# A gated state-space layer: the first tile in another order, the second tile's affine step on ScalarE and GpSimd

### What is the reference?

```python
xr, gate = jnp.split(x @ W_in.T, 2, axis=-1)          # 512 -> 2 x 1024
xr = xr + t_emb[:, None, :]
xc = silu(causal_conv(xr, W_conv, taps=4) + b_conv)
xn = layernorm(xc) * ln_g + ln_b
Bm, Cm, dt = jnp.split(xn @ W_xproj.T, 3, axis=-1)    # 16 each
dt = jnp.tanh(dt @ W_dt.T + b_dt) * 0.01
Ad = 1.0 + dt * -jnp.tanh(A_log)
Bd = Bm * jnp.minimum(norm(xn), 1.0)
def step(h, inputs):
    ad, bd, xt, ct = inputs
    h = jnp.clip(h * ad[:, :, None] + bd[:, :, None] * xt[:, None, :], -10.0, 10.0)
    return h, jnp.einsum('bd,bdh->bh', ct, h)
y = ys + D * xn
return x + y * silu(gate) @ W_out.T
```

### What was edited?

- Affine step of tile 1 (`xn[1]`): two passes of VectorE (`affine_second`) become one of ScalarE (`normalise(1)`) and two of GpSimd (`affine(1)`).
- Spreading of tile 1's rows (`expand`): from VectorE to GpSimd.
- Output weights: low part 1 goes behind `first_low_part` and `low_gate_x(0)` on GpSimd, low part 2 behind `convolve(3, 1)`; ScalarE makes high parts 2 and 3 later; the load of part 3 goes behind the transfers of `stack_first(1)`.
- TensorE: the four blocks of input product (1, 2) and (1, 3) each stand one place earlier, and `turn_coefs(1)` stands before `spread(0, 5)`.
- VectorE: `output_coefs(1)` one place earlier.

```diff
@@ SyncE
-            for i in range(2):
-                sp.wait_ge(wo_low, i + 1)
-                load_out(i + 2)
+            sp.wait_ge(wo_low, 1)
+            load_out(2)
             for T in range(TILES):
...
                 if U < TILES:
                     stack_first(U)
                 if T == 0:
+                    sp.wait_ge(wo_low, 2)
+                    load_out(3)
                     load_chunk(2)
@@ TensorE
             spread(0, 0)
+            input_blocks(1, 2, 0)
             spread(0, 1)
             project_sum(1)
-            input_blocks(1, 2, 0)
+            input_blocks(1, 2, 1)
             spread(0, 2)
             contract(0, 0)
-            input_blocks(1, 2, 1)
+            input_blocks(1, 3, 0)
             spread(0, 3)
-            input_blocks(1, 3, 0)
+            input_blocks(1, 3, 1)
             spread(0, 4)
             contract(0, 1)
-            input_blocks(1, 3, 1)
+            turn_coefs(1)
             spread(0, 5)
-            turn_coefs(1)
             gate(0, 0, KD, 0)
@@ ScalarE
             high_wo(0)
+            normalise(1)
+            high_wo(1)
             scale_last(2, 1)
-            high_wo(1)
             scale_taps(2, 1)
             square(1)
             high_part(1)
             finish_rows(1)
             high_gate_x(0)
-            high_wo(2)
             scale_last(3, 1)
             scale_taps(3, 1)
-            high_wo(3)
+            high_wo(2)
             high_coefs(1)
             silu_gate(0, 0)
             copy_coefs(1)
             silu_tile(2)
+            high_wo(3)
             silu_gate(1, 0)
@@ GpSimd
             def affine(U):
                 p = U % 2
-                pool.wait_ge(xhat_done, U - 1)
+                pool.wait_ge(xhat_done, U)
                 nc.gpsimd.tensor_tensor(xn[p][:], xn[p][:], grow[:], ALU.mult).then_inc(aff_step, 1)
                 pool.wait_ge(aff_step, U + 1)
                 nc.gpsimd.tensor_tensor(xn[p][:], xn[p][:], brow[:], ALU.add).then_inc(xn_done, 1)
@@
             def expand(U):
                 pool.wait_ge(rows_done, 2 * (U + 1))
-                pool.wait_ge(*read_out("sm", U - 1))
+                if U == 1:
+                    pool.wait_ge(first_low, 1)
+                else:
+                    pool.wait_ge(*read_out("sm", U - 1))
@@
             low_wg(3)
+            affine(1)
             low_wo(0)
-            low_wo(1)
             norm(1)
+            expand(1)
             first_low_part()
             low_gate_x(0)
+            low_wo(1)
             convolve(2, 1)
+            convolve(3, 1)
             low_wo(2)
-            convolve(3, 1)
             low_wo(3)
             pool.wait_ge(wo_low, 4)
             skip_term(1)
@@ VectorE
-            def expand_second():
...
-            def affine_second():
...
-                nc.vector.scalar_tensor_tensor(xn[1][:], xn[1][:], nmean[:], grow[:], ALU.add, ALU.mult).then_inc(aff_step, 1)
...
-                nc.vector.scalar_tensor_tensor(xn[1][:], xn[1][:], rstd[:], brow[:], ALU.mult, ALU.add).then_inc(xn_done, 1)
@@
-                if m == 2:
-                    affine_second()
-                if m == 3:
-                    expand_second()
                 if m == 4:
                     decays(1)
+                    output_coefs(1)
                 if m == 5:
-                    output_coefs(1)
                     limits(1)
                     input_coefs(1)
```

More of the change, by code:

```diff
@@ L1598, in convolve_part @@
                     keep_last(1, 1)
-            def affine_second():
-                dve.wait_ge(mean_done, 2)
-                dve.wait_ge(ssq_done, 2)
-                nc.vector.scalar_tensor_tensor(xn[1][:], xn[1][:], nmean[:], grow[:], ALU.add, ALU.mult).then_inc(aff_step, 1)
-                dve.wait_ge(aff_step, 2)
-                dve.wait_ge(rstd_done, 2)
-                nc.vector.scalar_tensor_tensor(xn[1][:], xn[1][:], rstd[:], brow[:], ALU.mult, ALU.add).then_inc(xn_done, 1)
             nc.vector.memset(expo[:, 0:1], -0.5)
```

### What did one profiled run look like?

The page is one execution under the profiler, slowest core; times in us unless marked ns, Lnnn a source line. Parts: engine busy times, 40 slices in busy tenths (PEclk is TensorE's granted clock), DMA queues, the critical chain, the costliest instruction groups (busy, mean ns, idle before and its releaser), DMA issues.

```text
span 603.4 us, 11124 instructions; the slowest of 8 cores (596.8 to 603.4 us)
## 1 busy us (share of the span) xinstructions
PE 569.5 (94%) x3672; PEld 357.3 (59%) x3672; DVE 457.3 (76%) x742; ACT 353.2 (59%) x853; POOL 433.4 (72%) x399
## 2 busy tenths in 40 slices
PE   5985899999999999999999999999999999999997
PEld 4863446566565756666565656656565655555555
DVE  3688787776868777786868777786868778888883
ACT  0456659475693848667594748657594747252301
POOL 2638397969788798968888697968889696746200
PEclk9989899999999999999999999999999999999998
DMA  7922321142321717344351625344251523121201
GB/s 196 309 74 76 118 91 59 64 169 76 142 68 61 246 67 230 124 137 172 92 188 65 224 97 173 113 140 171 82 194 64 162 76 99 56 100 60 84 1 53
DMA packets 38457, 71.98 MB, mean 119 GB/s; under 512 B 10096, under 2 KB 12016, under 8 KB 38400
## 3 DMA queue, kind: packets, MB, share of 16 engines
q1 hardware_dynamic: 38400, 71.28, 35.5%
HBM read 37.68 MB, written 8.39 MB: 76 GB/s over the span
## 4 chain that ended last, share of the span: by engine, by line
PE 74%; ACT 8%; POOL 6%; issue 6%; DVE 4%; DMA 1%; SPq 0%; DVEq 0%; ACTq 0%; POOLq 0%
PE py L675 17%; PE wb L702 14%; PE wb L616 12%; PE px L660 8%; PE wb L542 6%; PE wb L545 5%; POOL dx L1250 4%; ACT cf L1015 3%; DVE st L1495 3%; PE py L689 2%; ACT xn L929 2%; PE wb L589 2%; PE wb L645 1%; DMA win<-in_w_in 1%; ACT xn L970 1%
## 5 line engine op out<-in xcount | busy, mean ns | idle before, releaser
L1495 DVE CUSTOM_DVE_ANT_0 st<-px,st,lim 128x1024 f32<-128x1024 f32 x254 | 329.7, 1339 | 82.1 <-PE px L660 81.0
L675 PE MATMUL py<-st,lhc 128*32 128x512 f32 x1024 | 124.8, 606 | 3.3 <-issue 3.2
L1166 POOL TENSOR_TENSOR tap<-tap,later 128x512 f32<-128x512 f32 x78 | 94.1, 1207 | 4.1
L660 PE MATMUL px<-stack,cf 32*128 32x512 f32 x512 | 75.8, 495 | 8.2 <-DVE st L1495 8.1
L660 PEld LDWEIGHTS px<-stack,cf 32*128 32x128 f32 x512 | 31.3, 182 | 62.8 <-issue 29.5
L891 ACT ACTIVATE later<-wb,early_consts 128x256 f32<-128x256 f32 x156 | 64.1, 506 | 0.0
L1015 ACT ACTIVATE cf<-wb 64x512 fp32r<-64x512 f32 x64 | 38.0, 593 | 42.6 <-PE wb L645 41.4
L675 PEld LDWEIGHTS py<-st,lhc 128*32 128x32 f32 x1024 | 27.3, 110 | 59.9 <-issue 59.5
L616 PE MATMUL wb<-wg_hi,xg_hi 128*128 128x512 f32 x128 | 55.9, 437 | 3.8 <-ACT xn L970 3.0
L702 PE MATMUL wb<-wo_hi,yt_hi 128*128 128x512 f32 x120 | 52.9, 441 | 0.0
L542 PE MATMUL wb<-chunk_high,ring 128*128 128x256 f32 x256 | 52.5, 289 | 0.0
(11 more groups left out here) (187 smaller groups left out, 1070.3 us busy)
## 6 DMA issues: line engine op xcount, KB each, us to landing
stack<-xhi SPq DMA_DIRECT2D x256, 64.0 KB, 1.9
ring<-win_parts SPq DMA_DIRECT2D x32, 512.0 KB, 5.0
stack<-xn SPq DMA_DIRECT2D x224, 32.0 KB, 1.8
res<-in_xtok SPq DMA_DIRECT2D x16, 256.0 KB, 3.0
out<-res SPq DMA_DIRECT2D x15, 256.0 KB, 5.3
xt<-in_xT SPq DMA_DIRECT2D x7, 512.0 KB, 3.7
sg<-in_xgate SPq DMA_DIRECT2D x13, 256.0 KB, 2.9
st<-in_w_gate SPq DMA_DIRECT2D x4, 512.0 KB, 11.9
```

The lines of the kernel that those rows point to most:

```text
L660: mm = nc.tensor.matmul(px[g][:, h * HALF:(h + 1) * HALF], cf[rows, u, s, :], stack[rows, u, s, :], start=True, stop=True, tile_position=( ...
L675: mm = nc.tensor.matmul(py[sg_ * QROWS:(sg_ + 1) * QROWS, h * HALF:(h + 1) * HALF], lhc[T % 2][:, sg_, u, :], state(u, s, g)[:, h * HALF:( ...
L1166: nc.gpsimd.tensor_tensor(acc, acc, later[q % 2][tap - 1][:, :, :, 0:n].rearrange("p k n x -> p (k n) x"), ALU.add)\
L1495: nc.vector._custom_dve(ADD_SAT, out=state(u, s, g), in0=px[g][:], in1=before, s0=lim[T % 2][:, 0, col:col + 1], s1=lim[T % 2][:, 1, col:c ...
```

### How fast was the old version?

| | |
|---|---|
| time, median of 3 (lowest, highest) | 602.82 us (602.51, 605.38) |
| the profiled execution: time, span of its slowest core | 605.31 us, 603.4 us |
| spans of the 8 cores | 596.8 to 603.4 us |
| busy share PE, DVE, POOL, ACT | 94%, 76%, 72%, 59% |
| chain that ended last, by engine | PE 74%, ACT 8%, POOL 6%, issue 6%, DVE 4% |
| PE busy in 50 to 60, 60 to 70, 70 to 80, 80 to 90, 90 to 100 us | 5.43, 9.46, 7.37, 9.29, 9.59 us |
| POOL busy in the same stretches | 9.75, 0.72, 9.65, 9.69, 6.98 us |
| granted clock in them | 0.88, 0.78, 1.00, 1.00, 1.00 |

### Did it help?

About level: a run takes 0.26% more time than it did.

| | before | after |
|---|---|---|
| median of 14 runs each on one chip | 604.18 us | 605.29 us |
| ratio after / before, 95% interval | | 1.0026 [1.0014, 1.0037] |
| span of the slowest core, profiled execution | 603.4 us | 602.8 us |
| median span of the 8 cores, profiled execution | 600.05 us | 601.6 us |

The account below looks back on a forecast made before the run. From about 91 us TensorE is nearly full, so the start of its tile 1 work counts; GpSimd's 2.4 us added less 1.3 us slack gives 602.8 + 1.1 = 603.9 us, range 600.3 to 606.2.

Parts of the forecast that it names:

- the ring: Tile 0's loop between TensorE and VectorE, each waiting in turn; the change was to take 7.5 us off VectorE there.
- the middle of the recurrence runs 4 to 5 us earlier: Tile 0's updates around 70 us were expected 4 to 5 us earlier, with 7.5 us taken off VectorE.
- The lead does not reach the end: Into tile 1, TensorE waits for ScalarE's gate silu to free a bank; a later-loaded high part ahead eats the lead.
- The sum: GpSimd's row up to tile 1: 2.4 us added less 1.3 us slack, 1.1 us later at the gated output.
- 1.31 us of slack: Spare time in GpSimd's row of work up to tile 1 before the change, set against 2.39 us added.
- fitting into a wait: The spreading, moved to GpSimd, was to fit in the time GpSimd now waits for ScalarE.
- Up to 1 us more if the last load lands late: At the gated output, up to 1 us beyond the 1.1 us if the output weights' last load lands late.
- GpSimd can take the affine step in its idle time: GpSimd's 9.21 us free before the norm was to hold the two affine passes and one low part.
- The other side, about 600 us if the lead stays whole: Bank freed when coefficients' copies end, 3 us lead intact, GpSimd keeps up: about 600 us; faster by over 0.5% given 0.15.

### Why was the prediction right in its outcome, and which step of it failed?

The main cause of the 0.26% is the last load of the output weights. The change put it behind the twelve transfers of tile 1's low parts in SyncE's queue. In the changed kernel's trace it is issued at 81.60 us; ScalarE waits 1.91 us for it, GpSimd 2.43 us for the high part that ScalarE makes of it, and GpSimd's chain behind (low part, skip term, mean, gated output) ends with TensorE turning (transposing) the gated output 1.8 us later after the first update of tile 0 than before. With only that load moved forward, ahead of the twelve, the changed kernel took 0.9972 [0.9960, 0.9984] of the kernel before. Unmoved it took 1.0023 [1.0008, 1.0038] on a second chip of the same granted clock, and 1.0023 [1.0008, 1.0038] on the same chip with the gate's silu put ahead of the high part, an edit that moved the turn of the gated output by 0.2 us at most on the median core. So the lateness of one load is worth 0.5% and turns a gain of 0.3% into a loss.

The forecast was 1.1 us more than a time before of 602.8 us; measured were 1.1 us by the medians, 1.6 us by the ratio, on a time before of 604.2 us. That it came so near is in part luck: a cost that the forecast had in its sum was paid for, and one that it named as an extra took its place.

Point by point:

- **VectorE leaves the ring for 7.5 us less, and the middle of the recurrence runs 4 to 5 us earlier.** Right as to the middle: the ninth update starts 19.1 us after the first, before 24.2, so 5.1 us earlier. But nearly all of that arises where the spreading stood; the seventh update, behind the old place of the affine step, starts at 16.6 us, before 16.7 (medians of 8 cores), as VectorE now waits 4.03 us for TensorE there, whose input blocks the change also moved forward. A part of the 7.5 us looks like a wait for GpSimd: VectorE's spreading (each row's coefficients multiplied out to 128 x 384) took 2.50 us (70.95 to 73.45), ending 0.4 us after GpSimd's low part that began at 70.68 and ended at 73.03; on GpSimd, alone, the same spreading takes 0.84 us. The Trainium skill, in "SBUF — State Buffer", section "Who interferes with whom", says that a VectorE instruction with two SBUF inputs contends with a GpSimd instruction that reads SBUF, and that the shared port pair is an exclusive lock; the two times agree with that. No run here moved the spreading alone.
- **The lead does not reach the end, because ScalarE makes a high part of the output weights, with a later load, before the silu that frees TensorE's bank.** Right as to the event: on core 0 tile 1's first spread starts 3.2 us earlier after that first update (38.8 before, 35.6 after), and TensorE's turning of tile 2 only 0.2 us (41.57, 41.35). But this was not what set the end. With the silu put ahead of the high part that turning came 3.0 us earlier and the time stayed at 1.0023 of the kernel before: GpSimd's gated output came no sooner, and TensorE waited there.
- **The sum: 2.39 us more in GpSimd's row of work behind the norm (low part 1 of the output weights), less 1.31 us of slack, gives 1.1 us.** This step failed, though its result was near. It took for granted that the norm and what follows would not start earlier. They did: on core 0 the norm starts 18.2 us after the first update, before 20.5, so 2.3 us came back. The sum also put the spreading on GpSimd at nothing, as fitting into a wait; it took about 1.1 us between the norm and the next low part. From the norm to the point where GpSimd is ready for the last low part its row grew by 3.2 us (16.90 us, then 20.11), so it is there 0.9 us later than before, within the slack of 1.31 us. An estimate from these rows: had GpSimd not waited for the high part, its gated output would have started at 92.07 - 2.43 = 89.64 us, that is 43.5 us after the first update, or 43.9 us if ScalarE's row sums, which end at 89.54 us, had stayed where they are; before it was 44.0. With low part 1 back in its old gap and the load still late, the kernel was no faster (1.0026 of the kernel before, and 1.0023 for the changed kernel on the same chip), and GpSimd's wait for the high part grew from 2.6 to 5.4 us on the median core.
- **Up to 1 us more if the last load lands late.** This was named as an extra and was the whole of it: 2.43 us of waiting at the high part, of which 1.8 us reach the turn of the gated output.
- **GpSimd can take the affine step in its idle time.** Right: two passes of 2.37 and 2.36 us, and still 4.42 us idle before the norm. With the output weights' parts and loads put back and the affine step left on GpSimd, the kernel took 0.9993 [0.9981, 1.0006] of the kernel before, so moving it costs nothing that was measured.
- **The other side, about 600 us if the lead stays whole.** It did not come. How much of the lead can be kept is open: with the load alone moved forward the kernel gained 0.3%, with the output weights' parts and loads all put back nothing measurable, though the turn of its gated output ended 2.7 us earlier than in the changed kernel on the median core. There three of eight cores waited 1.5 to 1.8 us for the load of part 2, and TensorE was busy without a gap from 80 to 100 us at a mean granted clock of 0.81. Which of the two counts was not tried.

The weights' part alone, in the kernel before, cost 0.76% [0.62, 0.89]. The whole change costs only 0.26%, and in it that load is issued 3.0 us earlier after tile 0's first update (34.9 us, against 37.9 for the weights' part alone) and the gated output starts 4.0 us earlier (45.5, 49.5): the rest earned time, and the late load cost more than that.

### What carries over to other kernels?

When work moves to another place in an engine's program, follow what it releases before adding up that engine's busy time: here a moved step freed a staging buffer, the freed buffer allowed a load, and the load's place in the queue cost 2.5 us at the turn of the gated output, while putting the step itself back gained nothing. A queue that issues in program order is an engine too: the trace shows its issues (twelve in 7.5 to 8.5 us), and the load that two engines needed stood behind twelve transfers; issued ahead of them it cost nothing that was seen. And the largest wait of the stretch need not be the one that counts: taking away TensorE's wait of 3.3 us gained nothing while GpSimd's smaller one (2.4 us) was still behind it. In the same way the affine step's 2.56 us off VectorE became a wait for TensorE, and the update behind it started no earlier.

### What did the runs show of the hardware that was not expected?

- The same spreading of 128 x 384 elements took 2.50 us on VectorE, beside a GpSimd instruction that had begun 0.27 us earlier, and 0.84 us on GpSimd in the changed kernel; each was the same within 0.02 us on all 8 cores. While GpSimd was idle, at 45.99 us, a product of VectorE with two inputs and 1024 elements in each partition took 1.22 us, so an estimate for 384 is 0.5 us. A VectorE instruction's length beside one of GpSimd is not a measure of its own cost.
- On the chip where the changed kernel ran again its mean granted clock was 0.94, in windows of 10 us between 50 and 100 us 0.68 to 0.81 on core 0, and the kernel before took 618 us in place of 604. The ratio of the changed kernel was the same as on the first chip, 1.0023 and 1.0026, as fits a chain through a transfer, ScalarE and GpSimd. With the output weights put back TensorE had no gap left at that clock, and the turn of the gated output ended 4.0 us after GpSimd had started on it, in place of 3.3 us.
